# A state-space layer with a small MLP: rotated biases and state products move to other PSUM banks, and VectorE's passes for the next chunk move within its queue

## The chip, the cores and the metric

The kernel runs on one core of one Trainium2 chip. Its engines are TensorE (PE; its weight loads are listed as PEld), VectorE (DVE), ScalarE (ACT), GpSimd (POOL) and SyncE (SP, which issues the DMAs). Times are microseconds (us) of device time. The time of a kernel is the median of its runs.

## The reference

Input u is (4, 4096, 512): four sequences of 4096 tokens. The output is u + attention part + MLP part, both of the layer-normed input:

```python
xn = _layernorm(x, axis=-1)
x = x + _L0_attn_ref(xn, ...) + _L0_ffn_ref(xn, ...)
```

The attention part projects xn to z, x (32 heads of 32), B and C (64 states, shared by the heads), decay rates, a trapezoid gate and 16 angles. B and C are RMS-normed, get a bias per head, and are rotated by the angles. Then a recurrence over the tokens runs per head:

```python
h = a_t * h + x_t * gb_t          # state: 32 x 64 per head
y = einsum('bhpn,bhn->bhp', h, c_t) + D * x_t
out = einsum('bsk,dk->bsd', y * silu(z), W_out)
```

The MLP part is a 64-unit layer in which each unit has its own hidden layer of 16 ReLUs.

## The kernel before, in words

The 4096 tokens are worked through in 32 iterations of 128 tokens of all four sequences (512 columns in all). The recurrence of such a chunk is done as matrix products: a triangular decay matrix inside the chunk, and a state carried from chunk to chunk. One iteration has a `main` and a `tail`. `main` runs over 8 groups `g` of 4 heads; in its last group the next chunk is transposed and split into two float16 halves. `tail` makes the output projection of this chunk and all that the heads share in the next one.

Each engine has its own list of instructions, written out by hand in this order, and semaphores between them; nothing reorders the lists. The code counts `xyz_ok.at(it, k)` as "the k-th event of this kind in this iteration". PSUM has 8 banks of 512 float32 columns: gp0, gp1, dA, dB, cA, cB, y0, y1 (bank0 to bank7 where instructions are listed with numbers).

A group on TensorE, in order, with the lines of the profile:
- `products(2g+1)` (L1106): B against C, into cA and cB;
- from g = 1 on `to_heads(g-1)` (L1149): the state products of the group before, into gp1. It waits for `gate_ok(g+1)`, because gp1 still holds z of this group until VectorE's `silu(g)` has read it;
- `rotate` (L1180): rotated bias of B for the next group, into y1;
- `project` x of the next group into gp0 (L1078, 12 matmuls), then `rotate` of C into gp1;
- `outputs(2g+1)` (L1126, L1134) into y0, `products(2g+2)`, `turn_x` (L1141), `rotate` of the next B into y0;
- `project` z of the next group into gp1, `rotate` of the next C into y0;
- `outputs(2g+2)` into y1, and the chunk's contribution to the state (L1232) into gp0, which ScalarE copies to `fs` (L602) for the next group's `to_heads`.

A group on VectorE: `scores(2g+1)` (L838, two passes), `update_state(g-1)` (L857), the first two head passes `head(g+1, 0, 0)` and `head(g+1, 0, 1)` (L811: rotated bias times a scale plus the shared B or C), `combine(g, 0)` (L849, L851), `hidden` passes of the MLP (L867), `head(g+1, 1, 0)`, `scores(2g+2)`, `scale_x` (L822, two passes), `head(g+1, 1, 1)`, then work for the next chunk, `combine(g, 1)` and `silu(g+1)` (L829). The work for the next chunk is: in groups 1 to 4 the statistics of one sequence's block (L773, L777); in group 5 `refine` (L782, L784, L787, L789: a Newton step on 128x4 values) and two norm passes (L795); in group 6 two more norm passes. Group 5 has `silu` ahead of `combine`.

GpSimd, from the end of one group into the next: fades the state (L480), behind the fades of groups 2 and 4 (so at the start of groups 3 and 5) adds a bias to the residual (L487), and goes on with `finish` (L451, L454, L457) and the masks of later decay matrices (L465). `tail` has on TensorE the output projection `out_high` and `out_low` (L1245, L1246, L1253, L1256, L1257), the transposes L1310 and L1318, and the four `rotate` of group 0; SP loads the next chunk's input `xn` at L321, early in `main`.

The order of the work on VectorE is written here:

```python
if 1 <= g <= NB and pre:
    statistics(it + 1, [g - 1])
if NG - 3 <= g < NG - 1 and pre:
    b = 2 * (g - NG + 3)
    if b == 0:
        refine(it + 1)
    norm(it + 1, range(b, b + 2))
```

Of the kernel before, what the change touches and what calls it, by code (L numbers as in the profile page):

```python
# [111 lines left out]
def mixer(nc, u, w_in, w_out, w_ffn, pcols, bout, mh_bias, consts, out, n_iter):  # L112
    with ExitStack() as ctx:
# [91 lines left out]
        dbank, cbank, ybank = (dA, dB), (cA, cB), (y0, y1)  # L205
        xt_bank = (gp0, gp1, dA, dB)

        def head_bank(g, q, which):

            if g == 0:  # L210
                return cB if which else y0 if q else gp1
            return y0 if q else gp1 if which else y1
# [520 lines left out]
        def _(dve):  # L733
# [119 lines left out]
            def update_state(it, g):  # L853
# [3 lines left out]
                nc.vector.tensor_tensor(s, gp1[:, 0:256], s, ALU.add).then_inc(state_ok.sem, 1)  # L857
# [12 lines left out]
            def main(it, pre):  # L870
                for g in range(NG):
# [5 lines left out]
                    if g + 1 < NG:  # L877
                        head(it, g + 1, 0, 0)
                        head(it, g + 1, 0, 1)
                    elif pre:  # L880
                        low_half(it + 1, 0)
# [17 lines left out]
                    early = g == NG - 3  # L899
                    if 1 <= g <= NB and pre:  # L900
                        statistics(it + 1, [g - 1])
                    if NG - 3 <= g < NG - 1 and pre:
                        b = 2 * (g - NG + 3)
                        if b == 0:
                            refine(it + 1)
                        norm(it + 1, range(b, b + 2))
                    if early and g + 1 < NG:
                        silu(it, g + 1)
                    combine(it, g, 1)
                    if g + 1 < NG and not early:  # L910
                        silu(it, g + 1)
# [159 lines left out]
        def _(pe):  # L1071
# [38 lines left out]
            def outputs(it, n):  # L1110
# [9 lines left out]
                if i == 1 and g + 1 < NG:  # L1120
                    pe.wait_ge(head_ok.sem, head_ok.at(it, 4 * g + 5))
# [22 lines left out]
            def to_heads(it, g):  # L1144

                pe.wait_ge(fs_ok.sem, fs_ok.at(it, g + 1))
                for h in range(HG):
                    q, j = h // 2, h % 2
                    m = mm(gp1[DS * j:DS * j + DS, q * 128:q * 128 + 128].rearrange("p (b d) -> p b d", b=NB),  # L1149
# [3 lines left out]
            def rotate(it, g, q, which):  # L1153

                k = 4 * g + 2 * q + which
                if g == 0:
                    if q == 0 and which == 0:
                        pe.wait_ge(dec_ok.sem, dec_ok.at(it, 2))
                    elif q == 0:
                        pe.wait_ge(ft_ok.sem, ft_ok.at(it, 1))  # L1160
                    elif which == 0:
                        pe.wait_ge(out_ok.sem, out_ok.at(it - 1, NB - 1))
                    else:
                        pe.wait_ge(head_ok.sem, head_ok.at(it, 2))
                elif q == 0 and which == 0:
                    if g == 1:
# [3 lines left out]
                elif q == 0:  # L1170
# [215 lines left out]
```

## Time and profile before

| | |
|---|---|
| median of 3 runs | 4726.81 us (4726.12 to 4727.93) |
| the profiled execution | 4729.43 us, its span 4726.5 us |
| mean granted TensorE clock | 0.995 |
| TensorE busy | 4487.2 us, 95% of the span |
| VectorE busy | 3787.0 us, 80% |
| ScalarE busy | 3169.7 us, 67% |
| GpSimd busy | 1977.9 us, 42% |
| chain that ended last | PE 62%, DVE 25%, issue 7%, ACT 4% |

The busy share of TensorE is that of pipelined matmuls: the row of a 128x512 float16 matmul is 0.38 us long while the next one starts 0.22 us after it. So a gap between two rows is a lower bound of what a wait costs. The slices of the page are the same from the second to the last: TensorE 9 tenths, VectorE 7 or 8.

### The profile page before, as it was taken

The page shows a single profiled execution, that of the slowest core. Times are in us where ns is not written, and L with a number is a line of the kernel's source. Part 1 is how long each engine was busy: PE and PEld are TensorE (multiplying, and loading weights), DVE is VectorE, ACT ScalarE, POOL GpSimd, SP SyncE. Part 2 cuts the span into 40 slices and gives each one's busy share as a digit, 9 for nine tenths or more (in the row PEclk, how much of TensorE's full clock was granted, in tenths as well). Part 3 has the DMA queues.
Part 4 walks back from the last instruction along what each step waited for, and adds up shares of the span by engine and source line. Part 5 has one row for each costly group of instructions (what it writes and reads, how often), then busy time and mean ns, then how long its engine had stood idle before and what let it go on. Part 6 is the DMA issues. An engine that isn't in the chain of part 4 may idle for free.

```text
span 4726.5 us, 122710 instructions
## 1 busy us (share of the span) xinstructions
PE 4487.2 (95%) x42688; PEld 2831.3 (60%) x42688; DVE 3787.0 (80%) x6715; ACT 3169.7 (67%) x7496; POOL 1977.9 (42%) x1676
## 2 busy tenths in 40 slices
PE   1999999999999999999999999999999999999999
PEld 0566666566665666665666656666666666566665
DVE  6788888788887888887888887878878888878886
ACT  3576667676666666676666666666667666666665
POOL 3443344443444443344434444333444334443344
PEclk9999999999999999999999999999999999999999
DMA  4233322333313333223333233332233332233322
GB/s 124 77 116 101 98 75 83 118 112 97 96 63 105 116 107 96 79 76 118 115 96 95 68 99 118 106 94 87 71 115 116 100 96 70 92 118 109 96 87 68
DMA packets 364019, 457.24 MB, mean 97 GB/s; under 512 B 15267, under 2 KB 277667, under 8 KB 362915
## 3 DMA queue, kind: packets, MB, share of 16 engines
q1 hardware_dynamic: 363622, 450.86, 30.2%
q8 instruction: 382, 6.26, 0.6%
q14 instruction: 15, 0.12, 0.0%
HBM read 413.05 MB, written 37.75 MB: 95 GB/s over the span
## 4 chain that ended last, share of the span: by engine, by line
PE 62%; DVE 25%; issue 7%; ACT 4%; DVEq 1%; SPq 1%; DMA 0%; ACTq 0%; POOL 0%; POOLq 0%
PE bank L1078 22%; PE bank L1106 6%; PE bank L1246 5%; PE bank L1245 5%; DVE arena L822 4%; PE bank L1180 4%; PE bank L1253 4%; DVE ld L838 4%; DVE arena L811 3%; PE bank L1149 3%; PE bank L1126 3%; PE bank L1134 3%; DVE gate L829 3%; PE bank L1141 2%; DVE yc L849 2%
## 5 line engine op out<-in xcount | busy, mean ns | idle before, releaser
L538 ACT ACTIVATE ld<-ld,gw 128x128 f32<-128x128 f32 x3072 | 935.5, 389 | 7.5 <-issue 4.0
L1078 PE MATMUL bank<-x_hi,w_hi 128*128 128x512 f16 x2304 | 880.6, 382 | 17.1 <-DVE x_lo L801 11.8
L1078 PE MATMUL bank<-x_lo,w_hi 128*128 128x512 f16 x2304 | 878.0, 381 | 0.0
L1078 PE MATMUL bank<-x_hi,w_lo 128*128 128x512 f16 x2304 | 877.5, 381 | 0.0
L480 POOL TENSOR_TENSOR state<-state,dec 128x256 f32<-128x256 f32 x256 | 161.4, 630 | 1403.5 <-PE bank L1134 1381.8
L811 DVE SCALAR_TENSOR_TENSOR arena<-bank,scales,cshare 128x512 f32<-128x512 f32 x512 | 381.9, 746 | 324.5 <-PE bank L1180 324.3
L1106 PE MATMUL bank<-arena 64*128 64x128 f32 x8192 | 595.9, 285 | 2.9 <-issue 2.9
L838 DVE TENSOR_TENSOR ld<-bank,ld 128x512 f32<-128x512 f32 x768 | 491.8, 682 | 117.4 <-PE bank L1106 117.4
L1106 PEld LDWEIGHTS bank<-arena 64*128 64x128 f32 x8192 | 497.9, 187 | 100.0 <-issue 67.7
L553 ACT ACTIVATE sig<-bank,scales 128x512 f32<-128x512 f32 x256 | 175.9, 687 | 562.9 <-PE bank L1078 562.9
L465 POOL TENSOR_SCALAR_AFFINE_SELECT ld<-ld 128x1024 f32<-128x1024 f32 x384 | 422.0, 1107 | 220.2 <-DMA ld<-cum_all 220.2
L811 DVE SCALAR_TENSOR_TENSOR arena<-bank,scales,bshare 128x512 f32<-128x512 f32 x512 | 381.8, 746 | 146.9 <-PE bank L1180 146.4
L487 POOL TENSOR_TENSOR res<-res,bout_bc 128x512 f32<-128x512 f32 x128 | 183.4, 1433 | 752.6 <-DMA res<-in_u_dram 752.6
L547 ACT ACTIVATE x_t<-bank,scales 128x512 f32<-128x512 f32 x256 | 175.4, 685 | 423.1 <-PE bank L1078 415.1
L1180 PE MATMUL bank<-trig_h,rot 98*128 98x512 f16 x1024 | 388.0, 384 | 39.6 <-ACT feat_t L716 11.4
L1245 PE MATMUL bank<-wo_hi,arena_r 128*128 128x512 f32 x1024 | 422.6, 413 | 0.7 <-ACT arena_r L570 0.7
L451 POOL TENSOR_SCALAR arena<-x_t,pc 128x512 f32<-128x512 f32 x256 | 411.0, 1606 | 0.0
L1246 PE MATMUL bank<-wo_r,arena_r 128*128 128x512 f32 x1024 | 404.1, 395 | 0.0
L1078 PEld LDWEIGHTS bank<-x_hi,w_lo 128*128 128x128 f16 x2304 | 225.6, 98 | 277.1 <-issue 7.1
L454 POOL TENSOR_TENSOR arena<-arena,yc 128x512 f32<-128x512 f32 x256 | 326.1, 1274 | 144.8 <-DVE yc L851 126.5
L1078 PEld LDWEIGHTS bank<-x_lo,w_hi 128*128 128x128 f16 x2304 | 226.8, 98 | 264.8 <-issue 5.6
L1078 PEld LDWEIGHTS bank<-x_hi,w_hi 128*128 128x128 f16 x2304 | 226.0, 98 | 250.4 <-issue 20.7
(164 smaller groups left out, 8891.3 us busy)
## 6 DMA issues: line engine op xcount, KB each, us to landing
ld<-cum_all SPq DMA_DIRECT2D x384, 512.0 KB, 4.2
ecum<-ecum_all SPq DMA_DIRECT2D x256, 256.0 KB
arena<-cum_all SPq DMA_DIRECT2D x128, 512.0 KB, 4.5
xn<-in_u_dram SPq DMA_DIRECT2D x32, 1024.0 KB, 6.9
res<-in_u_dram SPq DMA_DIRECT2D x128, 256.0 KB, 3.2
out_dram<-res SPq DMA_DIRECT2D x128, 256.0 KB, 2.1
arena<-in_w_in_dram SPq DMA_DIRECT2D x4, 1216.0 KB, 9.1
wo<-in_w_out_dram SPq DMA_DIRECT2D x1, 2048.0 KB
```

The source lines that it names most:

```text
L451: nc.gpsimd.tensor_scalar(y[:, g, :], x_t[:, g % 2, :], col("D", g), None, ALU.mult).then_inc(dx_ok.sem, 1)
L454: nc.gpsimd.tensor_tensor(y[:, g, :], y[:, g, :], yc[:, :], ALU.add).then_inc(ysum_ok.sem, 1)
L465: nc.gpsimd.affine_select(out=v, in_=v, compare_op=ALU.is_ge, fill=BARRED, base=0, pattern=[[0, 2 * HG], [1, T]], channel_multiplier=-1).t ...
L538: e = nc.scalar.activation(v, v, ACT.Exp, bias=gw[:, 2 * i + b, h:h + 1])
L811: nc.vector.scalar_tensor_tensor(out=dst[:, g % 2, q, :], in0=bank[:, :], scalar=bias_down, in1=base[:, :], op0=ALU.mult, op1=ALU.add).the ...
L822: nc.vector.tensor_tensor(xs[:, g % 2, i].rearrange("p b (h d) -> p b h d", h=HG), src, w, ALU.mult).then_inc(xs_ok.sem, 1)
L838: m = nc.vector.tensor_tensor(v, cbank[j][:, :].rearrange("p (q t) -> p q t", q=2), v, ALU.mult)
L1078: m = mm(bank[:, :], w[:, k, c0:c0 + P], x[:, k, :], start=(k == 0 and i == 0), stop=(k == KD - 1 and i == 2))
L1106: m = mm(cbank[j][:, (2 * q + b) * T:(2 * q + b + 1) * T], bh[r, g % 2, q, tok:tok + T], ch[r, g % 2, q, tok:tok + T], start=True, stop=Tr ...
L1180: mm(head_bank(g, q, which)[:, :], rot[0:NR, which, 2 * pair:2 * pair + 2, :].rearrange("p j n -> p (j n)"), trig[0:NR, :], start=True, st ...
L1245: mm(bank[:, :], y_hi[k][:, tok:tok + T], wo_hi[:, k, :], start=(k == 0), stop=False)
L1246: mm(bank[:, :], y_hi[k][:, tok:tok + T], wo_r[:, k, :], start=False, stop=False)
```

## The change

The state products of a group (`to_heads`, read by `update_state`) go to bank dA in place of gp1, except those of the last group, which stay in gp1. All rotated biases of B go to dB, those of C to dA for the second pair of heads and for group 0, and to y1 for the first pair of the other groups. The waits follow: `to_heads` no longer waits for `gate_ok`; the projection of z into gp1 waits for `gate_ok` where it waited for `head_ok`; each `rotate` waits for the last reader of its new bank. In VectorE's list the statistics stand between `head(g+1, 0, 0)` and `head(g+1, 0, 1)`, as do `refine` in group 5 and the last two norm passes in group 6; the first two norm passes stand at the end of group 5; `silu` comes behind `combine` in every group.

```diff
-        dbank, cbank, ybank = (dA, dB), (cA, cB), (y0, y1)
+        cbank, ybank = (cA, cB), (y0, y1)
         def head_bank(g, q, which):
-            if g == 0:
-                return cB if which else y0 if q else gp1
-            return y0 if q else gp1 if which else y1
+            if which == 0:
+                return dB
+            return dA if q or g == 0 else y1
+
+        def state_bank(g):
+            return gp1 if g == NG - 1 else dA
@@ update_state
-                nc.vector.tensor_tensor(s, gp1[:, 0:256], s, ALU.add).then_inc(state_ok.sem, 1)
+                nc.vector.tensor_tensor(s, state_bank(g)[:, 0:256], s, ALU.add).then_inc(state_ok.sem, 1)
@@ VectorE, main
                     if g + 1 < NG:
                         head(it, g + 1, 0, 0)
+                        if 1 <= g <= NB and pre:
+                            statistics(it + 1, [g - 1])
+                        if g == NG - 3 and pre:
+                            refine(it + 1)
+                        if g == NG - 2 and pre:
+                            norm(it + 1, range(2, NB))
                         head(it, g + 1, 0, 1)
...
-                    early = g == NG - 3
-                    if 1 <= g <= NB and pre:
-                        statistics(it + 1, [g - 1])
-                    if NG - 3 <= g < NG - 1 and pre:
-                        b = 2 * (g - NG + 3)
-                        if b == 0:
-                            refine(it + 1)
-                        norm(it + 1, range(b, b + 2))
-                    if early and g + 1 < NG:
+                    combine(it, g, 1)
+                    if g + 1 < NG:
                         silu(it, g + 1)
-                    combine(it, g, 1)
-                    if g + 1 < NG and not early:
-                        silu(it, g + 1)
+                    if g == NG - 3 and pre:
+                        norm(it + 1, range(0, 2))
@@ outputs
                 if i == 1 and g + 1 < NG:
-                    pe.wait_ge(head_ok.sem, head_ok.at(it, 4 * g + 5))
+                    pe.wait_ge(head_ok.sem, head_ok.at(it, 4 * g + 6))
@@ rotate
-                if g == 0:
-                    if q == 0 and which == 0:
-                        pe.wait_ge(dec_ok.sem, dec_ok.at(it, 2))
-                    elif q == 0:
-                        pe.wait_ge(ft_ok.sem, ft_ok.at(it, 1))
-                    elif which == 0:
-                        pe.wait_ge(out_ok.sem, out_ok.at(it - 1, NB - 1))
+                if q == 0 and which == 0:
+                    if g == 0:
+                        pe.wait_ge(ms_ln.sem, ms_ln.at(it, 1))
                     else:
-                        pe.wait_ge(head_ok.sem, head_ok.at(it, 2))
-                elif q == 0 and which == 0:
-                    if g == 1:
+                        pe.wait_ge(head_ok.sem, head_ok.at(it, k - 1))
+                elif q == 0:
+                    if g == 0:
+                        pe.wait_ge(s_ok.sem, s_ok.at(it, 2))
+                    elif g == 1:
                         pe.wait_ge(out_ok.sem, out_ok.at(it, 0))
                     else:
                         pe.wait_ge(yc_ok.sem, yc_ok.at(it, 2 * g - 2))
-                elif q == 0:
-                    if g == 1:
-                        pe.wait_ge(gate_ok.sem, gate_ok.at(it, 1))
-                    else:
-                        pe.wait_ge(state_ok.sem, state_ok.at(it, g - 1))
                 elif which == 0:
-                    pe.wait_ge(yc_ok.sem, yc_ok.at(it, 2 * g - 1))
+                    pe.wait_ge(head_ok.sem, head_ok.at(it, k - 1))
+                elif g < 2:
+                    pe.wait_ge(head_ok.sem, head_ok.at(it, 2 if g == 0 else 4))
                 else:
-                    pe.wait_ge(head_ok.sem, head_ok.at(it, k))
+                    pe.wait_ge(state_ok.sem, state_ok.at(it, g - 1))
@@ TensorE, main
                     if g:
-                        pe.wait_ge(gate_ok.sem, gate_ok.at(it, g + 1))
                         to_heads(it, g - 1)
...
-                        pe.wait_ge(head_ok.sem, head_ok.at(it, 4 * g + 6))
+                        pe.wait_ge(gate_ok.sem, gate_ok.at(it, g + 1))
                         project(gp1, DI + (g + 1) * P).then_inc(z_mm.sem, 1)
                         rotate(it, g + 1, 1, 1)
                     elif pre:
-                        pe.wait_ge(exp_ok.sem, exp_ok.at(it, 2 * NG))
+                        pe.wait_ge(gate_ok.sem, gate_ok.at(it, NG))
@@ TensorE, tail: ahead of the projection of z(0)
-                pe.wait_ge(head_ok.sem, head_ok.at(n, 1))
+                pe.wait_ge(dec_ok.sem, dec_ok.at(n, 2))
```

On TensorE, at the start of group 1, right behind the last of its first products, the kernel before has this (bank1 is gp1, bank7 is y1):

```order
L1106 MATMUL bank5<-arena 128x128
L1149 MATMUL bank1<-feat,mh 64x128 [waits fs_ok,gate_ok]
L1149 MATMUL bank1<-feat,mh 64x128 x3
L1180 MATMUL bank7<-trig_h,rot 128x512 [waits yc_ok,fs_ok]
L1078 MATMUL bank0<-x_hi,w_hi 128x512
```

and the changed kernel this (bank2 is dA, bank3 is dB):

```order
L1108 MATMUL bank5<-arena 128x128
L1151 MATMUL bank2<-feat,mh 64x128 [waits fs_ok]
L1151 MATMUL bank2<-feat,mh 64x128 x3
L1162 REGISTER_ALU [waits fs_ok]
L1177 MATMUL bank3<-trig_h,rot 128x512 [waits head_ok]
L1080 MATMUL bank0<-x_hi,w_hi 128x512
```

The matmuls stand in the same order; the state products lost their wait for `gate_ok`, and the rotation behind them waits for a head pass in place of a combine.

On VectorE, in group 5 of the kernel before, from its first head pass to the gate of the next group, first the start:

```order
L811 SCALAR_TENSOR_TENSOR arena<-bank7,scales,bshare 128x512 [waits rot_mm]
L810 REGISTER_ALU
L811 SCALAR_TENSOR_TENSOR arena<-bank1,scales,cshare 128x512 [waits rot_mm]
L849 TENSOR_TENSOR yc<-bank6,ecum 128x256 [waits ysum_ok,e_in1,y_mm]
```

and its end:

```order
L811 SCALAR_TENSOR_TENSOR arena<-bank6,scales,cshare 128x512 [waits rot_mm]
L780 REGISTER_ALU
L782 TENSOR_TENSOR nt<-nt 128x4 [waits rstd0]
L784 SCALAR_TENSOR_TENSOR nt<-mv,pc,nt 128x4 [waits newton]
L787 TENSOR_SCALAR nt<-nt 128x4 [waits newton]
L789 TENSOR_TENSOR nt<-nt 128x4 [waits newton]
L795 TENSOR_SCALAR xn<-xn,mv,nt 128x512 [waits newton]
L795 TENSOR_SCALAR xn<-xn,mv,nt 128x512
L827 REGISTER_ALU
L829 SCALAR_TENSOR_TENSOR gate<-bank1,scales,sig 128x512 [waits y_ok,sig_ok]
L849 TENSOR_TENSOR yc<-bank7,ecum 128x256 [waits e_in1,y_mm]
```

In the changed kernel the same group's start holds the Newton step between the two head passes:

```order
L815 SCALAR_TENSOR_TENSOR arena<-bank3,scales,bshare 128x512 [waits rot_mm]
L784 REGISTER_ALU
L786 TENSOR_TENSOR nt<-nt 128x4 [waits rstd0]
L788 SCALAR_TENSOR_TENSOR nt<-mv,pc,nt 128x4 [waits newton]
L791 TENSOR_SCALAR nt<-nt 128x4 [waits newton]
L793 TENSOR_TENSOR nt<-nt 128x4 [waits newton]
L814 REGISTER_ALU
L815 SCALAR_TENSOR_TENSOR arena<-bank7,scales,cshare 128x512 [waits rot_mm]
L853 TENSOR_TENSOR yc<-bank6,ecum 128x256 [waits ysum_ok,e_in1,y_mm]
```

and its end the two norm passes behind the gate:

```order
L815 SCALAR_TENSOR_TENSOR arena<-bank2,scales,cshare 128x512 [waits rot_mm]
L853 TENSOR_TENSOR yc<-bank7,ecum 128x256 [waits e_in1,y_mm]
L855 TENSOR_TENSOR yc<-bank7,yc 128x256 [waits t1_ok]
L831 REGISTER_ALU
L833 SCALAR_TENSOR_TENSOR gate<-bank1,scales,sig 128x512 [waits y_ok,sig_ok]
L799 TENSOR_SCALAR xn<-xn,mv,nt 128x512 [waits newton]
L799 TENSOR_SCALAR xn<-xn,mv,nt 128x512
```

So the four small instructions of `refine` moved ahead of the second head pass, and the norm passes from ahead of the gate to behind it.

## Rows read from the trace of the kernel before

**Rows 1.** TensorE's waits over the whole span: total us, times, longest us

```profile
PE bank L1149 <- DVE gate L829: 88.0, 187, 1.4
...
PE bank L1180 <- ACT feat_t L716: 11.4, 31, 0.4
PE bank L1180 <- DVE res L916: 9.8, 31, 0.3
```

**Rows 2.** Timeline of TensorE, group 1 and start of 2: start us, us, instruction

```profile
1583.98 1.16 PE L1106 MATMUL bank<-arena 64*128 64x128 f32 x16
1585.07 0.66 PE L1149 MATMUL bank<-feat,mh 97*64 97x128 f32 x8
...
1594.64 0.65 PE L1126 MATMUL bank<-ld,arena 128*32 128x128 f32 x16
...
1596.83 1.16 PE L1106 MATMUL bank<-arena 64*128 64x128 f32 x16
1598.20 0.66 PE L1149 MATMUL bank<-feat,mh 97*64 97x128 f32 x8 [0.20 <-DVE gate L829]
```

**Rows 3.** Timeline of TensorE, starts of groups 6 and 7

```profile
1652.02 0.66 PE L1149 MATMUL bank<-feat,mh 97*64 97x128 f32 x8 [1.40 <-DVE gate L829]
1652.90 0.38 PE L1180 MATMUL bank<-trig_h,rot 98*128 98x512 f16 x1 [0.23 <-DVE yc L851]
...
1665.70 0.66 PE L1149 MATMUL bank<-feat,mh 97*64 97x128 f32 x8 [0.48 <-DVE gate L829]
```

**Rows 4.** Timeline of TensorE, end of a tail: first two rotations of group 0

```profile
1564.81 0.38 PE L1180 MATMUL bank<-trig_h,rot 98*128 98x512 f16 x1
1565.56 0.39 PE L1180 MATMUL bank<-trig_h,rot 98*128 98x512 f16 x1 [0.37 <-ACT feat_t L716]
```

**Rows 5.** Timeline of VectorE in group 1

```profile
1588.90 0.75 DVE L811 SCALAR_TENSOR_TENSOR arena<-bank,scales,cshare 128x512 f32<-128x512 f32 x1 [1.43 <-PE bank L1180]
1590.08 0.42 DVE L849 TENSOR_TENSOR yc<-bank,ecum 128x256 f32<-128x256 f32 x1 [0.42 <-PE bank L1134]
...
1592.61 1.28 DVE L838 TENSOR_TENSOR ld<-bank,ld 128x512 f32<-128x512 f32 x2
...
1595.66 0.68 DVE L773 BATCH_NORM_STATS2 stats<-xn 128x6 f32<-128x512 f32 x1
...
1596.60 0.42 DVE L849 TENSOR_TENSOR yc<-bank,ecum 128x256 f32<-128x256 f32 x1
```

**Rows 6.** Timeline of VectorE, `refine` in group 5 of one iteration

```profile
1504.70 0.15 DVE L782 TENSOR_TENSOR nt<-nt 128x4 f32<-128x4 f32 x1
...
1505.78 0.62 DVE L789 TENSOR_TENSOR nt<-nt 128x4 f32<-128x4 f32 x1
1506.44 1.29 DVE L795 TENSOR_SCALAR xn<-xn,mv,nt 128x512 f32<-128x512 f32 x2
```

**Rows 7.** Timeline of TensorE, VectorE and GpSimd, start of group 5

```profile
1636.27 1.16 PE L1106 MATMUL bank<-arena 64*128 64x128 f32 x16
...
1638.98 1.27 POOL L454 TENSOR_TENSOR arena<-arena,yc 128x512 f32<-128x512 f32 x1
...
1639.09 0.74 DVE L811 SCALAR_TENSOR_TENSOR arena<-bank,scales,bshare 128x512 f32<-128x512 f32 x1
...
1640.32 1.27 POOL L457 TENSOR_TENSOR arena<-arena,gate 128x512 f32<-128x512 f32 x1
...
1641.54 2.13 POOL L465 TENSOR_SCALAR_AFFINE_SELECT ld<-ld 128x1024 f32<-128x1024 f32 x2
```

**Rows 8.** Timeline of the prologue: a small VectorE pass under a long GpSimd one

```profile
53.49 8.81 POOL L442 TENSOR_TENSOR wo_r<-wo,wo_hi 128x4096 fp32r<-128x4096 f32 x1
...
56.33 6.00 DVE L782 TENSOR_TENSOR nt<-nt 128x4 f32<-128x4 f32 x1 [0.60 <-ACT nt L526]
```

**Rows 9.** Loads of xn (L321): issues of one window, landing over the span from 130 us

```profile
L321 SPq DMA_DIRECT2D xn<-in_u_dram x2: 383/384/384, 1575.7 to 1719.3; - x2
...
DMA to landing us min/median/max: 5.8/6.8/8.2
```

More of the change, by code:

```diff
@@ L1148, in to_heads @@
                     q, j = h // 2, h % 2
-                    m = mm(gp1[DS * j:DS * j + DS, q * 128:q * 128 + 128].rearrange("p (b d) -> p b d", b=NB),
+                    m = mm(state_bank(g)[DS * j:DS * j + DS, q * 128:q * 128 + 128].rearrange("p (b d) -> p b d", b=NB),
                            mh[:, g * HG + h, :], fs[:, :, HD * h:HD * h + HD], start=True, stop=True, skip_group_check=True)
```

## The prediction, made before the changed kernel was run

> **What bounds the kernel now.** I read the page first. TensorE is busy for 95% of the span in every slice, and the chain that ended last is TensorE for 62% and VectorE for 25%. So TensorE sets the pace, and VectorE interrupts it somewhere. TensorE's list of waits says where [rows 1]. One wait outweighs the rest: the state products (L1149) wait for the gate pass of VectorE (L829) 187 times, 88.0 us. 187 is 31 x 6 + 1: six groups in each of the 31 iterations that prepare a next chunk. Two small ones come 31 times each, at rotations (L1180): 11.4 us and 9.8 us.
>
> The timeline shows what a group costs without the wait. From the first products of group 1 at 1583.98 to those of group 2 at 1596.83 are 12.85 us, and the state products stand 1.09 us behind the first products [rows 2]. In group 2 they stand 1.37 us behind (1598.20 - 1596.83): 0.28 us lost, where the gap shown is 0.20. A shown gap is thus some 0.07 to 0.08 short of the loss. In group 6 the gap is 1.40, in group 7 it is 0.48 [rows 3].
>
> Why does the gate come late? In groups 1 to 4 VectorE does a statistics pass ahead of it, 0.94 us to the next row (1595.66 to 1596.60), while earlier in the same group it had stood idle for 1.43 us ahead of its second head pass [rows 5]. In group 5 it does the Newton step and two norm passes, 1.74 (1504.70 to 1506.44) + 1.29 us [rows 6].
>
> **The change part by part.** I count per iteration and multiply by 31.
>
> *The wait of the state products goes.* 88.0 / 31 = 2.84 us are shown [rows 1], and six waits at about 0.07 make the loss 3.25. What is late next is ScalarE's copy of fs, which the products still need. In group 1 they start with no gap 1.09 us behind the first products [rows 2], so fs is there by then, and I put this at nothing. ScalarE's two 4-element instructions for the next chunk could push fs back in one group; I bound that at 0.3 us.
>
> In group 7 not all is won. TensorE would reach `outputs(15)` about 2.3 us into the group (1.09, then 0.59 for the state products and some 0.6 for four transposes). VectorE's scores can only start when the first products are done, 1.2 us in, and take 1.2 us (the x2 row is 1.28 long [rows 5]). They end at 2.4, so 0.18 us stays. Won: 3.25 - 0.18 = 3.07.
>
> *The combine ahead of a rotation in group 6.* The rotation at 1652.90 waited 0.23 for the combine, because the early gate had pushed that back. It stands 0.88 us behind the state products, whose row is 0.66 with about 0.07 overlap, so 0.3 is lost [rows 3]. Now the rotation goes to dB, and its reader is long done. Won: 0.30.
>
> *The tail's rotations.* The second one follows the first by 0.75 us where a matmul of this size needs 0.22 [rows 4]: 0.53 lost to ScalarE's copy out of cB. It now goes to dA and needs nothing late. The third waited for VectorE's residual sum in y0, 9.8 / 31 = 0.32 [rows 1]; it now goes to dB, whose head pass is done before the output matmuls between them are. I take 0.31. Won: 0.84, if VectorE follows; it has slack there, since its next work waits for these same rotations.
>
> Sum: 3.07 + 0.30 + 0.84 = 4.21 us per iteration, 31 x 4.21 = 130.5 us.
>
> *The statistics in the pause.* 0.94 us into 1.43 [rows 5]: nothing, in four groups. Ahead of the second head pass they would cost only what goes beyond the pause.
>
> *The norm passes.* The first two now stand behind the gate of group 5, 1.2 us ahead of scores. TensorE asks for these scores only 4.8 us into the group (at its `outputs`, right behind the rotation that the second head pass at 4.92 reads), and even late they end near 3.5: nothing. The other two fill group 6's pause; 1.2 to 2.4 us there (the upper end if GpSimd holds them up) leaves group 6 about level, since it has one hidden pass less, 0.5 us. Bounds 0 and 0.3 us; I take 0.
>
> *The Newton step in group 5's pause.* This is where I expect something to be given back. VectorE can finish scores late by a certain amount. In group 1 it starts the second head pass 4.92 us into the group (1588.90), and ends scores at 1593.8, 0.8 us before TensorE's `outputs` at 1594.64, 10.66 us in. In between it waited about 0.5 us once (0.42 shown at L849) [rows 2, 5]. So the second head pass may start up to 4.92 + 0.8 + 0.5 = 6.2 us into the group without a loss. Beyond that TensorE waits one for one, and the scale and head passes behind it move along.
>
> The Newton step would start when the first head pass is done, 1639.09 + 0.66 = 1639.75, or 3.45 us into the group, which began at 1636.27 [rows 7]. At the length of the trace (1.74 [rows 6]) it would end at 5.2: free. But here GpSimd is in the middle of its work: L454 until 1640.25, L457 from 1640.32 to 1641.6, two L465 back to back until 1643.7, which is 7.4 us into the group. And a small VectorE pass can be held by a GpSimd one: in the prologue L782, 0.15 us elsewhere, took 6.00 us and ended at 62.33 just behind L442, which ended at 62.30 [rows 8]. Later GpSimd runs beside `refine` too: L789 takes 0.62 there for 4 elements a row [rows 6].
>
> The Trainium skill (SBUF — State Buffer, "Who interferes with whom") says that a VectorE instruction with two SBUF inputs, or in a two-port mode, and a GpSimd instruction exclude each other for the whole of the one that came first. The prologue agrees (6.00 us). By that rule alone all four instructions would wait for one GpSimd pass each, which is rival 1 below.
>
> From the rows: the first waits for L454, until 4.0 us into the group. The second can start 0.03 us later, while L457 starts 0.07 later: it slips in just ahead, I take it. The third then waits for L457, until 5.35, the fourth for the first L465, until 6.45. The second head pass starts at 6.5 to 6.55: 0.35 us beyond the 6.2. Bounds: 0 if nothing is held, 1.37 if the second instruction is too late and all four wait, so that the pass starts at 7.55.
>
> Sum: 4.21 - 0.35 = 3.86 us per iteration, x 31 = 119.7 us. From the profiled execution's 4729.4 that gives 4609.7. The median of the runs stands 2.6 us lower: 4607.
>
> **The rivals.**
> 1. *GpSimd holds all four instructions of the Newton step.* Lost 1.37 in place of 0.35: (4.21 - 1.37) x 31 = 88, 4639. For it: in the prologue each later instruction was late too, and the margin by which the second slips in is 0.04 us. Against: L789 under a running GpSimd pass lost 0.47 us and not all of it [rows 6].
> 2. *GpSimd holds up nothing that matters.* 4.21 x 31 = 130.5: 4596. For it: the slack of 1.3 us, and that same L789. Against: rows 8.
> 3. *The gate was not the only thing.* fs or the head passes are late as well, or the tail's gain is taken back by VectorE there: the 0.84 and 0.3 go, (3.86 - 1.14) x 31 = 84: 4642. For it: VectorE is busy 80% and its slack in a group is under 1 us. Against: in group 1, without the wait, nothing else showed [rows 2].
> 4. *Slower.* The statistics of the first block are now needed from 1587.5 on, not 1595.7. The load of xn is issued at 1575.7 and landed within 8.2 us in all cases [rows 9], 1583.9: 3.6 us of slack. If it came later, the whole queue of VectorE would stand behind it: second head pass, combine, scores, and TensorE for these. It decides from 3.6 + 0.5 left of the pause + 0.8 + the 3.86 gained = 8.8 us later, a landing at 17 us. At 19 us: 31 x 2 = 62 us, 4789. Nothing in rows 9 comes near.
> 5. *It doesn't do what it says*, because the projection of z into gp1 now waits for the gate in place of the state products. That projection begins 7.8 us into the group (`outputs` at 10.66 less 13 matmuls of 0.22), the gate ends 1.3 us into it at the latest (1596.60 + 1.5 less 1596.83 [rows 2, 5]): it never waits. Time as before, 4727.
>
> **How the numbers follow.** Forecast 0.48; rival 1 0.22; rival 2 0.15; rival 3 0.09; slower 0.04; as before 0.02. Range: from 4590 (rival 2 and a few us) to 4644 (rivals 1 and 3, and the outer bound of the norm passes, 0.3 x 31 = 9, in part). About 0.2% of the time, 9 us, is what a measurement here can tell from no change. All but rivals 4 and 5 are faster by far more: faster 0.94, same 0.02, slower 0.04.
>
> **What the new profile would show.** Right: no wait of the state products for the gate; TensorE's groups 1 to 4 at 12.85 us each; no waits at the rotations; statistics between the two head passes at 0.9 us with VectorE still waiting up to 0.5 us behind them; in group 5 small passes of 0.5 to 1.3 us, and a wait of `outputs` (L1128) for scores of about 0.3 us, 31 times. If that wait is 1.3 us, rival 1; if absent, rival 2. Wrong would be: a period over 12.85 in groups 2 to 4, a new wait of the state products for ScalarE, statistics that wait for a DMA, or L1108 and L1228 waiting for VectorE in every group.

## The result and the profile after

| | before | after |
|---|---|---|
| median | 4727.37 us (4726.12 to 4731.12, 4 runs) | 4644.18 us (4642.75 to 4645.96, 4 runs) |
| span of the profiled run | 4726.5 us | 4641.1 us |
| ratio | | 0.9826, 95% interval 0.9812 to 0.9841 |

The changed kernel is 83.2 us faster, 36.5 less than forecast. 4644.18 lies just outside the range, which ended at 4644.

TensorE's waits over the whole span answer to [rows 1]; columns as there:

```profile
PE bank L1128 <- DVE arena L842: 34.8, 31, 1.1
PE bank L1108 <- issue: 19.3, 20, 2.0
PE bank L1080 <- DVE x_lo L805: 11.7, 32, 1.7
PE bank L1128 <- DVE ld L842: 8.1, 32, 1.4
```

The three waits of [rows 1] are gone. In their place stand two. The output matmuls (L1128) wait for VectorE's pass `scores` (L842) 31 times, 1.1 us each: once in each iteration. And the first products of an iteration (L1108) wait 20 times for "issue": for nothing the profile shows as an engine's or a DMA's work. The other two were there before.

The timeline of TensorE in the changed kernel, first a group 2 and its start, then the tail's rotations, then group 5:

```profile
1431.23 1.16 PE L1108 MATMUL bank<-arena 64*128 64x128 f32 x16
1432.32 0.66 PE L1151 MATMUL bank<-feat,mh 97*64 97x128 f32 x8
...
1400.05 0.60 PE L1177 MATMUL bank<-trig_h,rot 98*128 98x512 f16 x2
...
1469.79 1.16 PE L1108 MATMUL bank<-arena 64*128 64x128 f32 x16
...
1480.14 0.38 PE L1177 MATMUL bank<-trig_h,rot 98*128 98x512 f16 x1
1481.64 0.64 PE L1128 MATMUL bank<-arena 128*32 128x128 f32 x16 [1.12 <-DVE arena L842]
```

State products 1.09 us behind the first products with no gap (in [rows 2] group 2 had 1.37), two rotations in one row of 0.60 ([rows 4] had 0.37 of wait between them), and a stall in group 5. Without it L1128 would stand 0.31 behind the rotation, as in other groups; so it costs 1.50 - 0.31 = 1.19 us.

What ended late there is seen on VectorE, with GpSimd beside it, in the same group 5:

```profile
1472.50 1.27 POOL L458 TENSOR_TENSOR arena<-arena,yc 128x512 f32<-128x512 f32 x1
1473.85 1.27 POOL L461 TENSOR_TENSOR arena<-arena,gate 128x512 f32<-128x512 f32 x1
1475.07 2.14 POOL L469 TENSOR_SCALAR_AFFINE_SELECT ld<-ld 128x1024 f32<-128x1024 f32 x2
...
1473.19 0.60 DVE L786 TENSOR_TENSOR nt<-nt 128x4 f32<-128x4 f32 x1
1473.82 1.31 DVE L788 SCALAR_TENSOR_TENSOR nt<-mv,pc,nt 128x4 f32<-128x4 f32 x1
1475.17 1.02 DVE L791 TENSOR_SCALAR nt<-nt 128x4 f32<-128x4 f32 x1
1476.22 1.00 DVE L793 TENSOR_TENSOR nt<-nt 128x4 f32<-128x4 f32 x1
1477.15 0.74 DVE L815 SCALAR_TENSOR_TENSOR arena<-bank,scales,cshare 128x512 f32<-128x512 f32 x1
```

Each of the four small passes ends with a GpSimd pass: 1473.79 with L458 (1473.77), 1475.13 with L461 (1475.12), 1476.19 and 1477.22 with the two L469. The second, L788, starts at 1473.82, a little ahead of L461 (1473.85), and is held all the same. It does so in all 31 iterations of this trace: 0.02 to 0.03 us ahead by its start, 1.31 to 1.32 us long, and at its end 0.01 to 0.02 us behind L461's. The second head pass starts 1477.15 - 1469.79 = 7.36 us into the group; 6.2 was the limit of [rows 2, 5]. 7.36 - 6.2 = 1.16, against 1.19 measured.

That is rival 1's mechanism and nearly its price. But its time, 4639, came out without the second wait, at L1108.

### The profile page after: what moved, and what is told of

It reads as the page before. It is cut to its first block, busy times and chain, and to the rows that moved or that the text cites. A ratio compares the mean times of both kernels' runs of the same rounds, so it can differ in the third digit from the quotient of the medians.

```text
span 4641.1 us, 122269 instructions
## 1 busy us (share of the span) xinstructions
PE 4460.1 (96%) x42688; PEld 2830.2 (61%) x42688; DVE 3891.3 (84%) x6715; ACT 3168.5 (68%) x7496; POOL 1965.6 (42%) x1676
## 4 chain that ended last, share of the span: by engine, by line
PE 86%; DVE 8%; issue 4%; SPq 1%; DMA 0%; DVEq 0%; ACT 0%; POOL 0%; ACTq 0%
PE bank L1080 29%; PE bank L1108 11%; PE bank L1128 6%; PE bank L1136 6%; PE bank L1249 5%; PE bank L1242 5%; PE bank L1241 5%; PE bank L1228 5%; PE bank L1177 5%; PE bank L1143 3%; PE bank L1151 2%; DVE arena L815 1%; DVE ld L842 1%; DVE x_lo L805 1%; PE bank L1089 1%
## 5 line engine op out<-in xcount | busy, mean ns | idle before, releaser
L842 DVE TENSOR_TENSOR ld<-bank,ld 128x512 f32<-128x512 f32 x768 | 492.3, 682 | 169.8 <-PE bank L1108 167.9
L1108 PE MATMUL bank<-arena 64*128 64x128 f32 x8192 | 595.5, 285 | 19.5 <-issue 19.3
L1108 PEld LDWEIGHTS bank<-arena 64*128 64x128 f32 x8192 | 498.0, 187 | 117.0 <-issue 84.7
L469 POOL TENSOR_SCALAR_AFFINE_SELECT ld<-ld 128x1024 f32<-128x1024 f32 x384 | 420.1, 1103 | 224.1 <-DMA ld<-cum_all 224.1
L455 POOL TENSOR_SCALAR arena<-x_t,pc 128x512 f32<-128x512 f32 x256 | 401.1, 1567 | 0.0
L458 POOL TENSOR_TENSOR arena<-arena,yc 128x512 f32<-128x512 f32 x256 | 327.6, 1280 | 89.0 <-DVE yc L855 68.1
```

Of the source, the lines that this page charges most:

```text
L455: nc.gpsimd.tensor_scalar(y[:, g, :], x_t[:, g % 2, :], col("D", g), None, ALU.mult).then_inc(dx_ok.sem, 1)
L458: nc.gpsimd.tensor_tensor(y[:, g, :], y[:, g, :], yc[:, :], ALU.add).then_inc(ysum_ok.sem, 1)
L469: nc.gpsimd.affine_select(out=v, in_=v, compare_op=ALU.is_ge, fill=BARRED, base=0, pattern=[[0, 2 * HG], [1, T]], channel_multiplier=-1).t ...
L842: m = nc.vector.tensor_tensor(v, cbank[j][:, :].rearrange("p (q t) -> p q t", q=2), v, ALU.mult)
L1108: m = mm(cbank[j][:, (2 * q + b) * T:(2 * q + b + 1) * T], bh[r, g % 2, q, tok:tok + T], ch[r, g % 2, q, tok:tok + T], start=True, stop=Tr ...
```

## The experiments

The medians of the kernel before differed a little with each set of runs (4727.4, 4732.1, 4730.3, 4729.8), so the ratios are what is compared; the changed kernel has 0.9826, and it was not run again beside the others. A difference below that is given in us of the medians can be off by some 5 us for that.

**Newton step where GpSimd idles.**

```diff
@@ between head(it, g + 1, 0, 0) and head(it, g + 1, 0, 1)
-                        if g == NG - 3 and pre:
-                            refine(it + 1)
@@ between scale_x(it, g + 1) and head(it, g + 1, 1, 1)
+                        if g == NG - 3 and pre:
+                            refine(it + 1)
```

> The changed kernel with the four small instructions of the Newton step (L786 to L793) moved from between the first two head passes of group 5 to behind the scaling of x in the same group, where GpSimd stands idle. If a GpSimd pass on SBUF holds each of these small passes, they now take about 0.8 us together in place of 3.9, the wait of the output matmuls for the scores (L1128, 1.19 us each, 31 times) goes, and the time falls by 31 x 1.19 = 37 us, from 4644 to about 4607. If the stall has another cause (the second head pass is late because the bank or the rotation is), the wait stays and the time stays at 4644 within 5.

4604.77 us (4598.67 to 4615.20), ratio 0.9734 (0.9721 to 0.9747). The wait of L1128 for L842 is gone. The instructions of the tile `nt` in this kernel (ns: least, median, most):

```profile
L786 DVE TENSOR_TENSOR nt<-nt x32: 150/153/6868, 57.0 to 4406.4; 128x4 f32<-128x4 f32 x32
L788 DVE SCALAR_TENSOR_TENSOR nt<-mv,pc,nt x32: 222/223/1184, 63.9 to 4406.6; 128x4 f32<-128x4 f32 x32
L791 DVE TENSOR_SCALAR nt<-nt x32: 170/170/8734, 65.1 to 4406.8; 128x4 f32<-128x4 f32 x32
L793 DVE TENSOR_TENSOR nt<-nt x32: 161/161/165, 73.9 to 4407.0; 128x4 f32<-128x4 f32 x32
```

0.71 us for the four, where they took 3.93. 39 us won by the medians (44 by the ratios), 37 expected: the stall was the Newton step's. The maxima are the prologue's, under long GpSimd passes, as in [rows 8].

**One GpSimd pass fewer under it.**

```diff
-                    if g in (2, 4):
-                        offset(it, g // 2 - 1)
+                    if g in (2, 6):
+                        offset(it, g // 4)
```

> The changed kernel with nothing changed on VectorE; GpSimd adds the second residual bias behind the fade of group 6 in place of group 4, so that its masks and products in group 5 start about 1.27 us earlier. If GpSimd's passes are what holds the Newton step, one pass fewer lies under it, the second head pass of group 5 starts some 1.0 to 1.3 us earlier and the stall of 1.19 us falls to 0 to 0.3: 4644 - 31 x 0.95 = about 4615. If small VectorE passes are just slow at that place, nothing moves: 4644. A cost of the moved instruction in group 6 or 7, if it holds a norm pass there, would give back up to 0.3 us an iteration (9 us).

4611.70 us (4596.20 to 4615.31), ratio 0.9743 (0.9730 to 0.9757); expected 4615. The wait of L1128 for L842 arena is gone. Nothing on VectorE was moved, and the same passes now read:

```profile
L786 DVE TENSOR_TENSOR nt<-nt x32: 717/721/6185, 54.8 to 4391.8; 128x4 f32<-128x4 f32 x32
L788 DVE SCALAR_TENSOR_TENSOR nt<-mv,pc,nt x32: 1005/1006/1185, 61.0 to 4392.6; 128x4 f32<-128x4 f32 x32
L791 DVE TENSOR_SCALAR nt<-nt x32: 1021/1021/8734, 62.2 to 4393.6; 128x4 f32<-128x4 f32 x32
L793 DVE TENSOR_TENSOR nt<-nt x32: 161/164/166, 71.0 to 4394.7; 128x4 f32<-128x4 f32 x32
```

The fourth is free, since GpSimd has finished; three are held. The four take 2.91 us. That GpSimd holds them is thus shown from its own side: its work alone was moved. The Trainium skill (SBUF — State Buffer, "Who interferes with whom") has the exclusion last for a whole instruction; the rows of the changed kernel agree for passes that start behind GpSimd's (L791 1.02 and L793 1.00 us for 4 elements a row). For L788 (1.31) the recorded starts would have VectorE first, and GpSimd's pass was not the one that waited.

**Banks alone, order alone.** First the new banks with VectorE's old order:

```diff
@@ ahead of head(it, g + 1, 0, 1)
-                        if 1 <= g <= NB and pre:
-                            statistics(it + 1, [g - 1])
-                        if g == NG - 3 and pre:
-                            refine(it + 1)
-                        if g == NG - 2 and pre:
-                            norm(it + 1, range(2, NB))
@@ behind head(it, g + 1, 1, 1)
+                    early = g == NG - 3
+                    if 1 <= g <= NB and pre:
+                        statistics(it + 1, [g - 1])
+                    if NG - 3 <= g < NG - 1 and pre:
...
+                    if early and g + 1 < NG:
+                        silu(it, g + 1)
```

> The other PSUM banks and the waits that follow from them, with VectorE's order of the kernel before. The banks carry the gain: the wait of the state products for the gate goes (3.25 us an iteration), the rotations' waits go (0.30 + 0.84), a group 7 that waits 0.5 us for its scores gives some back; no Newton stall. That is 3.9 us x 31 = 120 us off 4727: 4607, or 4620 if the loop's back edge costs TensorE the same 0.43 us an iteration as in the changed kernel. The rival is that the order is needed as well: with the gate still late the projection of z or the scores wait in its place, and the time stays above 4650.

4620.45 us (4614.02 to 4623.47), ratio 0.9762 (0.9749 to 0.9775): the upper of the two numbers. Then the old banks with the new order (the diff is against the changed kernel; the waits of the kernel before come back too and are left out here):

```diff
-        def state_bank(g):
...
-            if which == 0:
-                return dB
-            return dA if q or g == 0 else y1
+            if g == 0:
+                return cB if which else y0 if q else gp1
+            return y0 if q else gp1 if which else y1
```

> The kernel before in its banks, with VectorE's new order. The gate comes early, so the wait of the state products for it goes almost as with the banks (3.25 - 0.18), and the rotation of group 6 is free (0.30), but the tail's rotations wait as before (0.84 stays) and the Newton step costs its 1.19: 2.2 us x 31 = 68 us off 4727, about 4659. The rival is that the gate stays late because combine now stands ahead of it and the banks are what frees TensorE: then 1 us an iteration or less is won and the time is above 4690.

4664.27 us (4662.64 to 4666.18), ratio 0.9857 (0.9842 to 0.9872); expected 4659. Either half takes the wait for the gate away, so they don't add up: 0.9762 and 0.9857 apart, 0.9826 together. The order without the banks meets its Newton stall at another place, the third rotation in group 5, which waits there for the combine behind the held passes; these are TensorE's waits in it:

```profile
PE bank L1178 <- DVE yc L851: 37.9, 31, 1.2
PE bank L1178 <- ACT feat_t L716: 11.4, 31, 0.4
PE bank L1178 <- DVE res L914: 9.9, 31, 0.3
```

The banks alone beat the change as made, by 0.0064 or 30 us.

**The wait at the back edge: less DMA.** In the changed kernel SyncE issues four broadcasts `ld<-cum_all` (512 KB each) ahead of the loop's branch, in the iteration shown 8.2 to 5.7 us ahead of it. The instructions of the loop's own line on TensorE's sequencer (PEldq, which runs ahead of the matmuls), first over the whole run, then in one iteration:

```profile
L277 PEldq COMPARE_BRANCH  x31: 88/3843/5320, 267.4 to 4507.5; - x31
...
L277 PEldq COMPARE_BRANCH  x1: 5085/5085/5085, 834.7 to 834.7; - x1
L277 PEldq BRANCH_PREFETCH_HINT  x1: 36/36/36, 839.9 to 839.9; - x1
```

and TensorE's first products behind it:

```profile
838.26 0.38 PE L1080 MATMUL bank<-x_hi,w_lo 128*128 128x512 f16 x1
840.38 0.83 PE L1108 MATMUL bank<-arena 64*128 64x128 f32 x10 [1.74 <-issue]
```

The branch is one instruction of 5.09 us here, 3.84 in the median. While it lasts, TensorE lives on what is queued: from 834.7 to 838.6 (840.38 - 1.74), 3.9 us. The first products start 0.55 us behind the end of the branch (839.83), so a branch begins to cost at 3.9 - 0.55, about 3.3 us. The iterations of the trace bear that out: those with a branch of up to 3.3 us are 140.5 us long, one of 4.08 us adds 0.8, one of 4.98 us 1.8. In the kernel before, the same row is

```profile
L273 PEldq COMPARE_BRANCH  x31: 88/1418/2952, 273.8 to 4593.4; - x31
```

So the branch, not TensorE's work, had become 2.4 us longer. The queue covers 2.8 us there, so that branch costs from 2.2 us on. The share and the rate of the DMA engines around it, in windows of 2 us of the changed kernel (the last two columns):

```profile
832.70:834.70 2.00, 2.00 (x11) 1.58 (x9) 1.61 (x3) 1.83 (x7) 0.00 (x0) 1.00 1.07 266
834.70:836.70 2.00, 2.00 (x10) 0.98 (x9) 2.00 (x4) 1.14 (x4) 1.09 (x1) 1.00 0.70 206
```

The first test took 512 KB away ahead of the branch:

```diff
@@ SyncE, main: behind the branch
-                for n in range(LD_SLOTS - 1, LD_SLOTS + 1):
+                for n in range(LD_SLOTS - 2, LD_SLOTS + 1):
@@ SyncE, first_spreads: ahead of it
-                for k in range(3, LD_SLOTS - 1):
+                for k in range(3, LD_SLOTS - 2):
```

> The changed kernel, with the broadcast of the fourth decay matrix (512 KB) issued by SyncE behind the loop's back edge, with the fifth and sixth, and not ahead of the last two output stores. The first products of an iteration wait for nothing but their own instructions: summed over the iterations, 20 us of waits ahead of L1108. If the fetch of those instructions is held up by DMA traffic at the branch (DMA engines busy 1.11 of one queue's time in the 2 us ahead of it and 0.83 behind it, against 0.76 and 0.56 in the kernel before), the wait falls by more than half and the time by 8 to 15 us, from 4644 to about 4633. If the fetch is late only because TensorE's sequencer reaches the branch at another place of the code, nothing moves.

4620.20 us (4619.68 to 4621.57), ratio 0.9766 (0.9753 to 0.9780): 24 us won by the medians (28 by the ratios), more than the 8 to 15 expected. The wait of L1108 is gone and the branch's median is 2.74 us, under the 3.3 that cost nothing. I had sized it by the shown gaps, 19.3 us; those miss the short ones.

**Both causes taken away**, by the first edit and this one:

> The Newton step moved to where GpSimd is idle, and the broadcast of the fourth decay matrix issued behind the back edge. With both causes gone: 4605 of the first edit alone, less 8 to 15 us, about 4593, if the DMA traffic is what holds the fetch; 4605 if it isn't.

4583.69 us (4582.75 to 4586.40), ratio 0.9690 (0.9677 to 0.9704), 60 us under the change as made; with the next run it is the fastest version of the study. Its waits of TensorE:

```profile
PE bank L1188 <- DVE xn L799: 73.4, 1, 73.4
PE bank L1080 <- DVE x_lo L805: 11.7, 32, 1.7
PE bank L1128 <- DVE ld L842: 8.4, 33, 1.4
```

The first is the prologue's; the other two were in the kernel before as well. The branch's median is 2.84 us. With the third broadcast moved too (`LD_SLOTS - 3`):

> As the run with both edits, and the broadcast of the third decay matrix behind the back edge as well: 1 MB less of DMA ahead of it. By the DMA theory the last of the waits for instructions goes, a further 0 to 5 us, about 4590. The rival is that the third matrix is now late: GpSimd masks it before the scores of group 1, about 12 us into an iteration; if the broadcast lands after that, scores and TensorE wait 1 us or more an iteration, and the time is above 4620.

4583.48 us (4580.28 to 4583.83), ratio 0.9687 (0.9673 to 0.9700): the same. There was nothing left to win, and the third matrix was not late. The second 512 KB took little more off the branch (median 2.71 us).

**The tail's rotations in their old banks.** My story then was that TensorE, 0.84 us earlier in the tail, reaches the branch deeper in the DMA traffic. On top of the first edit:

```diff
+            if g == 0:
+                return cB if which else y0 if q else gp1
...
-                pe.wait_ge(dec_ok.sem, dec_ok.at(n, 2))
+                pe.wait_ge(head_ok.sem, head_ok.at(n, 1))
                 project(gp1, DI).then_inc(z_mm.sem, 1)
```

> The changed kernel with the Newton step where GpSimd is idle, and with the four rotations of group 0, in the tail, in the banks and with the waits of the kernel before. TensorE then loses the 0.84 us an iteration that the tail had won (26 us), but reaches the branch later against the DMA traffic; if that earliness is what brought the wait for instructions, it falls from 0.5 to about 0.15 us an iteration and 11 us come back: 4605 + 26 - 11 = 4620. If the wait for instructions has nothing to do with the tail's rotations it stays, and the time is 4631.

4667.01 us (4663.63 to 4678.73), ratio 0.9862 (0.9847 to 0.9877): neither 4620 nor 4631. The trace is that of the longest of its runs, 4678.73. The wait grew, where the story has it shrink. The wait of L1108 and the branch in this kernel:

```profile
PE bank L1108 <- issue: 52.5, 30, 2.1
...
L277 PEldq COMPARE_BRANCH  x31: 88/3987/4218, 268.9 to 4544.0; - x31
```

The branch is as long as in the changed kernel, though the traffic is that of the kernel before (the DMA engines' share in the 2 us ahead of the branch was 0.75 in the mean of the iterations, 0.76 before, 1.11 in the changed kernel). And the queue covers only 2.8 us: the last rotations wait for the residual sum again, so TensorE's sequencer can't run ahead. So the tail's gain had made room for the branch, not trouble, and the branch's length had a cause beside the traffic.

**Same code at other addresses.** TensorE's list is 1481 instructions an iteration before and 1467 after, weight loads not counted (2815 and 2801 with them). To move the loop and nothing else:

```diff
             pe.wait_ge(ind_ready, 4)
+            for _ in range(64):
+                pe.sem_inc(pe_pad, 1)
             loop(pe, main, tail)
```

With 64, and with `range(128)`:

> The changed kernel with 64 semaphore instructions of TensorE ahead of its loop, which do nothing but move the loop to other addresses (a fetch brings 16 KB). If where the loop lies against the pieces that are fetched sets how long the branch takes, its 3.97 us change by 1 us or more, down (4644 - 0.7 x 31 = about 4622) or up (above 4670). If the DMA traffic alone sets it, 4644 within 8.

> As the run with 64 instructions, with 128. By the theory of addresses the branch of one of the two differs by 1 us or more from 3.97; by DMA traffic alone both are at 4644 within 8.

4620.54 us (4617.62 to 4621.92), ratio 0.9770 (0.9757 to 0.9782), and 4618.68 us (4617.23 to 4622.86), ratio 0.9767 (0.9755 to 0.9780). All of the loss at the back edge is gone in both, with the DMAs where they were (share 1.10 and 1.11 in the 2 us ahead of the branch). The branch with 64 and, as a second row, with 128:

```profile
L278 PEldq COMPARE_BRANCH  x31: 88/360/396, 266.8 to 4482.2; - x31
...
L278 PEldq COMPARE_BRANCH  x31: 88/360/396, 266.1 to 4481.8; - x31
```

0.36 us. And the kernel before, with 128:

> The kernel before with 128 such instructions ahead of TensorE's loop. By the theory of addresses its short branch (1.68 us, as short as 0.70) may become one of 2.6 us and more, which the 2.77 us of queued matmuls cover only in part: up to 31 x 1.3 = 40 us slower than 4727. By DMA traffic alone, 4727 within 8.

4721.98 us (4718.86 to 4727.27), ratio 0.9987 (0.9978 to 0.9996). Its branch takes 0.36 us too: my guess of the sign was wrong. The span fell by 6.2 us (4726.5 to 4720.3); 3.4 of them are what its iterations with a branch over 2.2 us had lost there.

**Without the hint.** The loop has at its top one instruction BRANCH_PREFETCH_HINT on each engine; here TensorE's is left out.

```diff
-                with nc.Fori(1, n_iter, ..., hint_back_edge=True) as it:
+                with nc.Fori(1, n_iter, ..., hint_back_edge=eng is not nc.tensor) as it:
```

> The changed kernel without the one BRANCH_PREFETCH_HINT of TensorE's loop (at its top). The branch at the back edge takes TensorE's sequencer 3.97 us on average here (2.88 to 5.32), while its queued matmuls cover 3.83; in the kernel before it takes 1.68 (0.70 to 2.95) and the queue covers 2.77. If in the changed kernel the hint's fetch never comes ahead of the branch and does nothing, the branch stays at 4 us and the time at 4644 within 5. If it still helps, the branch takes longer and the time rises by 31 x 1 us or more, above 4670.

4707.64 us (4694.24 to 4715.34), ratio 0.9950 (0.9936 to 0.9965). The branch's median is 5.52 us, and the first products wait 69.3 us in all:

```profile
L277 PEldq COMPARE_BRANCH  x31: 83/5520/7662, 269.0 to 4575.6; - x31
...
PE bank L1108 <- issue: 69.3, 30, 4.2
```

So the hint works in the changed kernel too, but only in part: 5.5 us without it, 3.8 with it, 0.36 with it and the loop elsewhere. Not all of the loss of this run is the branch: its trace has 44 us at the lower granted clock (0.5, 1.2 GHz) behind the prologue, that of the changed kernel 7, and about half of such a stretch is lost.

The Trainium skill (Runtime: NRT & Kernel Launch, "Instruction fetch mechanics") says that instructions are fetched in blocks of 16 KiB in sequence and that a taken branch whose target lies outside the two blocks at hand stalls for a DMA fetch. The changed kernel's branch of 3.84 us agrees, and so do the packets below. That the same loop closes in 0.36 us with 64 idle instructions ahead of it is not in that rule.

**The packets that bring instructions.** The trace lists them apart, in the DMA queue `q8 instruction`, each of 16 KB: 12 in an iteration, and 13 without the hint. The rows of that queue in the changed kernel from 834.7 to 839.8 us, which is the branch shown above, and in the run with 64 idle instructions in the 8 us ahead of its branch (820.8 to 828.8 us):

```profile
q8 instruction: 1, 0.02, 1.4%
...
q8 instruction: 1, 0.02, 0.7%
```

In the changed kernel there is none in the 20 us ahead of that branch, and with 64 idle instructions none during it. The last packet that has landed when the branch ends, over 30 iterations (medians, us):

| kernel | it begins, from the start of the branch | the branch ends behind the packet's end |
|---|---|---|
| changed | 1.26 later | 1.44 |
| before | 1.15 earlier | 1.44 |
| 512 KB less ahead | 0.27 later | 1.42 |
| old tail | 1.57 later | 1.48 |
| changed, 64 idle instructions | 6.41 earlier | 5.82 |
| changed, 128 | 15.44 earlier | 14.78 |
| before, 128 | 18.39 earlier | 17.15 |

In the first two rows the 1.44 never leaves 1.34 to 1.53, while the branch itself varies from 2.88 to 5.32 us and from 0.69 to 2.95. The trace doesn't say which engine a packet serves; that it ends at the same distance ahead of TensorE's branch in every iteration ties it to that branch. So a long branch is one that waits for a packet of instructions, and its length follows when that packet begins and how long it takes. Less DMA traffic lets it begin about 1 us earlier; with 64 or 128 idle instructions it begins 6 to 18 us ahead of the branch, and then nothing is waited for.

What stays open: what starts that packet, and so which property of the address decides. No run varied the address finely. That idle instructions act through the place of the code, and not through something else about them, is the plainest reading, not shown apart.

## Why the prediction was off

**Right.** The gate's wait, the rotation of group 6 and the tail's rotations all went. I put these at 4.21 us an iteration. From one branch to the next an undisturbed iteration took 143.60 us before, 140.52 after; with the Newton stall added back that is 143.60 - 140.52 + 1.19 = 4.27. Without the stall and with no loss at the back edge (both edits) it is 139.33, again 4.27 less. The statistics in the pause cost nothing. In group 1 of the changed kernel VectorE still idled behind them:

```profile
1434.63 0.68 DVE L777 BATCH_NORM_STATS2 stats<-xn 128x6 f32<-128x512 f32 x1
1435.47 0.18 DVE L781 BATCH_NORM_AGGREGATE mv<-stats 128x2 f32<-128x6 f32 x1 [0.16 <-DVE stats L777]
1436.15 0.75 DVE L815 SCALAR_TENSOR_TENSOR arena<-bank,scales,cshare 128x512 f32<-128x512 f32 x1 [0.49 <-PE bank L1177]
```

That is the 1.43 of [rows 5] less 0.94. Also right: ScalarE's copy `fs` was not late, the norm passes cost TensorE nothing (no wait of its list leads to L799 but the prologue's), the z projection never waited, xn was in time.

**The step that failed first: the Newton step at 0.35.** The mechanism, the bound (1.37), the slack (6.2 us) and the sign to look for (a wait of L1128, 31 times, "1.3 us for rival 1") were right. The value rested on one guess: that L788, 0.04 us ahead of GpSimd's product, would slip in. It started 0.03 us ahead, and so in every iteration, and was held for the whole 1.31 each time. I had taken the start in one profile, in a list that was about to be changed, as a race I could call; the three other passes I had as held. Measured 1.19: (1.19 - 0.35) x 31 = 26.0 us.

**The step that was missing: the back edge.** The chain of the kernel before was 7% "issue", and I gave that share no thought: neither what TensorE's own instruction stream costs at the loop's end nor that the edit changes it. Now the iterations: with 128 idle instructions each takes 140.52 us, and those of the changed kernel are 24.5 us longer in all. Two of them have a stretch of lower clock (3.4 us together), so 21.1 us were lost at the back edge. The same sum for the kernel before is 3.4 us. Net 17.7 us, as a side effect of TensorE's code and of the traffic, which no term or rival held. The spans say the same: 4641.1 - 4615.4 = 25.7, less 3.4 for the two stretches, is 22.3; 4726.5 - 4720.3 = 6.2, less 1.7 for one stretch more, is 4.5; net 17.8.

**The balance.** Forecast 119.7 us off; the spans fell by 4726.5 - 4641.1 = 85.4; missing 34.3. Newton 26.0 and back edge 17.7 are 43.7; so 9.4 came from elsewhere. 2 of them are the 4.27 for 4.21. Some 5 are iterations of the kernel before that ran 1.7 us long because the granted clock was at its lower level (0.5, 1.2 GHz) for 3.4 us, five of them against two in the changed kernel; one of them, and the iteration behind it, in windows, and that stretch alone (the clock is the third number from the right):

```profile
1850.00:1993.00 143.00, 138.95 (x1321) 87.04 (x1320) 115.24 (x208) 97.71 (x232) 59.21 (x51) 0.99 0.29 93
1993.00:2136.00 143.00, 138.22 (x1329) 87.17 (x1329) 115.88 (x208) 98.58 (x234) 60.47 (x52) 1.00 0.31 96
...
1941.00:1944.40 3.40, 3.40 (x10) 1.19 (x9) 1.13 (x3) 0.00 (x0) 2.67 (x3) 0.50 0.21 77
```

What lowered the clock isn't told by the trace. The other 2 to 3 us I can't assign.

**The rivals.** Rival 1 (0.22) was the mechanism that held; its 4639 lacked the 17.7 of the back edge and had 1.37 for 1.19. Rival 3's number, 4642, was nearest, for no reason that it gave. The range's upper end was built from these two and a part of the norm's 9 us, with nothing for a cost that was on no list.

## What to carry to other kernels

A small VectorE pass on SBUF is priced by what GpSimd does at that moment, not by its own length: put it where GpSimd idles (0.71 us against 3.93), and if two starts lie as close as the 0.03 us here, take the worse. After any edit to the code of a loop read the duration of its branch on the engine that bounds, beside what that engine has queued, and look when the last packet of instructions came: here 64 idle instructions won 24 us without touching a single wait. Of two remedies for one stall, run each alone: the banks alone gave more than banks and order together.

## What the runs showed of the hardware

- A branch at a loop's end took TensorE's sequencer 0.36, 1.42, 2.74, 3.84, 3.99 or 5.52 us (medians). The code's place, the DMA traffic ahead of it and the hint each changed that. 64 or 128 idle instructions ahead of the loop brought it to 0.36.
- In the kernel before and in the changed one the branch ended 1.34 to 1.53 us behind the end of a 16 KB packet of the instruction queue, in each of 30 iterations. Where that packet had landed over 5 us ahead of the branch's end, the branch took 0.36 us.
- Of a long branch only what went beyond TensorE's queued matmuls cost time: from 3.3 us on in the changed kernel, from 2.2 us on in the kernel before.
- 512 KB less of DMA ahead of the branch took 1.1 us off it (3.84 to 2.74); a further 512 KB took 0.1 (2.84 to 2.71, both without the Newton stall).
- GpSimd held a 128x4 VectorE pass that by the trace started 0.02 to 0.03 us ahead of its own pass as fully as one that started behind: 1.31 us, in 31 of 31 iterations. How the recorded start lies to the moment at which the two engines meet isn't told by the trace.
- A stretch of 3.4 us at the lower granted clock (1.2 GHz) made an iteration 1.7 us longer, in five iterations of the kernel before.
